# Gate broadcasts issued from SyncE's queue between the weight loads, in place of ScalarE's

**Profile.** One profiled execution on the slowest core, in us unless ns is written; L12 is line 12 of the kernel. 1 busy time (PEld: TensorE's weight loads), 2 busy tenths in 40 slices (PEclk: granted clock), 3 DMA queues, 4 the chain that ended last, 5 costly groups with the idle time before them and its releaser, 6 DMA issues.

```text
span 371.8 us, 3793 instructions
## 1 busy us (share of the span) xinstructions
PE 281.3 (76%) x1126; PEld 219.7 (59%) x1126; DVE 255.5 (69%) x380; ACT 181.5 (49%) x289; POOL 149.5 (40%) x96
## 2 busy tenths in 40 slices
PE   0848523686439969794887999629999989999982
PEld 0636322475328858582665778418877768888851
DVE  5898899969647797889979577514654664544443
ACT  1651664176014758354755766124444565454424
POOL 0010161701135943794695636323533354334300
PEclk9995958596959998998899999957999999999997
DMA  7600000201124220221112322325323142233101
GB/s 199 236 0 1 2 1 0 76 9 42 69 102 149 85 81 4 86 74 54 42 54 76 85 78 53 119 101 158 108 85 86 46 124 85 86 103 124 40 1 56
DMA packets 12929, 27.71 MB, mean 75 GB/s; under 512 B 1328, under 2 KB 4016, under 8 KB 12784
## 3 DMA queue, kind: packets, MB, share of 16 engines
q1 hardware_dynamic: 10272, 23.07, 20.3%
q10 hardware_dynamic: 2640, 4.44, 3.4%
HBM read 26.32 MB, written 1.18 MB: 74 GB/s over the span
## 4 chain that ended last, share of the span: by engine, by line
PE 41%; DVE 30%; issue 11%; ACT 7%; ACTq 6%; DMA 3%; SPq 1%; POOL 1%; DVEq 0%; POOLq 0%
PE ps L1125 21%; PE ps L1136 12%; ACTq L412 6%; ACT hh L430 3%; PE ps L1047 3%; DVE h L841 2%; DMA x<-in_xT 2%; DVE slot L758 2%; PE ps L1079 2%; DVE hl L847 2%; PE ps L1226 2%; PE ps L1086 1%; DVE slot L715 1%; DVE slot L774 1%; DVE slot L727 1%
## 5 line engine op out<-in xcount | busy, mean ns | idle before, releaser
L203 POOL TENSOR_TENSOR wlo<-raw,whi 128x768 fp32r<-128x768 f32 x48 | 94.5, 1969 | 68.8 <-ACT whi L419 68.8
L1125 PE MATMUL ps<-x2h,whi 128*128 128x512 f32 x192 | 80.9, 421 | 2.8 <-issue 2.8
L430 ACT ACTIVATE hh<-h 128x512 fp32r<-128x512 f32 x48 | 30.3, 630 | 104.2 <-DVE h L841 76.9
L1125 PE MATMUL ps<-x2l,whi 128*128 128x512 f32 x192 | 77.8, 405 | 0.0
L847 DVE TENSOR_TENSOR hl<-h,hh 128x512 fp32r<-128x512 f32 x48 | 36.7, 765 | 53.6 <-ACT hh L430 53.6
L1136 PE MATMUL ps<-hh,whi 128*128 128x512 f32 x96 | 40.4, 420 | 31.0 <-DVE hl L847 31.0
L251 POOL TENSOR_TENSOR sg<-sg,gates 128x512 f32<-128x512 f32 x24 | 36.1, 1506 | 68.7 <-ACT sg L425 54.1
L1125 PE MATMUL ps<-x2h,wlo 128*128 128x512 f32 x192 | 60.7, 398 | 2.5 <-POOL wlo L203 2.5
L841 DVE TENSOR_TENSOR h<-ps,sg 128x512 f32<-128x512 f32 x48 | 32.9, 685 | 35.6 <-PE ps L1125 28.7
L419 ACT ACTIVATE whi<-raw 128x768 fp32r<-128x768 f32 x48 | 40.3, 840 | 18.1 <-PE ps L1136 16.0
L1125 PEld LDWEIGHTS ps<-x2h,whi 128*128 128x128 f32 x192 | 37.9, 198 | 11.8 <-issue 3.4
(11 more groups left out here) (128 smaller groups left out, 389.5 us busy)
## 6 DMA issues: line engine op xcount, KB each, us to landing
raw<-in_experts SPq DMA_DIRECT2D x48, 384.0 KB, 3.0
gates<-gate_rows ACTq DMA_DIRECT2D x16, 256.0 KB
x<-in_xT SPq DMA_DIRECT2D x4, 256.0 KB, 6.1
ctx<-in_ctxT SPq DMA_DIRECT2D x1, 1024.0 KB, 10.0
wp<-in_wproj SPq DMA_DIRECT2D x1, 768.0 KB, 7.7
out<-dx SPq DMA_DIRECT2D x1, 512.0 KB, 4.0
out<-dx SPq DMA_DIRECT2D x2, 256.0 KB, 2.4
wp<-in_wproj SPq DMA_DIRECT2D x1, 256.0 KB, 6.3
```

Of the source, the lines that this page charges most:

```text
L203: nc.gpsimd.tensor_tensor(wlo[i % SLOTS][:, :], raw[i % 2][:, :], whi[i % SLOTS][:, :].bitcast(f32), ALU.subtract).then_inc(s["w_lo"], 1)
L430: nc.scalar.activation(hh[i][:, :], h[i][:, :], ACT.Copy).then_inc(s["hh"], 1)
L1125: last = mm(ps[:, 4 + 2 * i + which, :], part[w_][:, a:a + P], x_[:, k, hf * HT:(hf + 1) * HT], start=(m == 0), stop=(m == len(parts) - 1))
```

**Starting point.**

- median of 3 runs (lowest to highest): 372.41 us (372.32 to 373.43)
- profiled execution: 373.64 us, span 371.8 us
- mean granted TensorE clock: 0.898 of full speed
- PE, DVE, ACT, POOL busy: 281.3, 255.5, 181.5, 149.5 us
- chain of waits that ended last: PE 41%, DVE 30%, issue 11%, ACT 7%, ACTq 6% (all of it the gate broadcasts, L412)
- weight loads (raw), 48 of 384 KB: 3.0 us from issue to landing, median
- gate broadcasts, 16 of 256 KB: 523 / 1094 / 3045 ns per issue (least, median, most)

**Reference program.**

```python
logits = x @ router_w.T
probs = softmax(logits)
rw, sel = top_k(probs, 8); rw = rw / sum(rw)
for e in range(32):                       # w_gate, w_up: 256 x 96, w_down: 96 x 256
    w_e = sum(where(sel == e, rw, 0))     # the gate of expert e, per token
    h = silu(x @ wg[e]) * (x @ wu[e])
    acc = acc + h @ wd[e] * w_e[:, None]
x = layernorm(x + acc)
```

**Change tried.** SyncE issues the broadcasts, in its own program between two weight loads: for the first half after load 4 and ahead of load 5, for the second half after load 26 and ahead of load 27. It waits there for the write of the gate rows. The loops of loads are cut where the broadcasts stand; each load's own waits are as before. ScalarE still writes the gate rows, and goes on without waiting for that write.

```diff
-            def refill(w, row):
+            def refill(w, i, row):
+                sp.wait_ge(s["w_hi"], w - 1)
+                sp.wait_ge(s["w_lo"], w - 1)
+                sp.dma_start(raw[i][:, :], experts[ds(row, 1)].rearrange("a p n -> (a p) n")
+                             ).then_inc(s_raw[i], 16)
+
+            def load_gates(hf):
+                sp.wait_ge(s_rows, 16 * (hf + 1))
+                for gr in range(GROUPS):
+                    sp.dma_start(gates[:, hf, gr, :],
+                                 gate_rows[hf, EG * gr:EG * (gr + 1), :].unsqueeze(1).to_broadcast(
+                                     [EG, IG, HT])).then_inc(s_gates[gr], 16)
+
+            for w in range(2, 5):
+                refill(w, w % 2, w)
+            load_gates(0)
+            refill(5, 1, 5)
+            with sp.Fori(3, TILES // 2) as q:
                 for i in range(2):
-                    sp.wait_ge(s["w_hi"], w + i - 1)
-                    sp.wait_ge(s["w_lo"], w + i - 1)
-                    sp.dma_start(raw[i][:, :], experts[ds(row + i, 1)].rearrange("a p n -> (a p) n")
-                                 ).then_inc(s_raw[i], 16)
-
-            with sp.Fori(1, TILES // 2) as q:
-                refill(2 * q, 2 * q)
-            with sp.Fori(0, TILES // 2) as q:
-                refill(2 * q + TILES, 2 * q)
+                    refill(2 * q + i, i, 2 * q + i)
+            for w in range(3):
+                refill(TILES + w, w % 2, w)
+            load_gates(1)
+            refill(TILES + 3, 1, 3)
+            with sp.Fori(2, TILES // 2) as q:
+                for i in range(2):
+                    refill(2 * q + i + TILES, i, 2 * q + i)
...
                 act.wait_ge(s["gateT"], hf + 1)
                 act.dma_start(gate_rows[hf], gateT[:, :]).then_inc(s_rows, 16)
-                act.wait_ge(s_rows, 16 * (hf + 1))
-                for gr in range(GROUPS):
-                    act.dma_start(gates[:, hf, gr, :],
-                                  gate_rows[hf, EG * gr:EG * (gr + 1), :].unsqueeze(1).to_broadcast(
-                                      [EG, IG, HT])).then_inc(s_gates[gr], 16)
```

**Predicted.** VectorE was taken as near the next stage's limit in the first half, TensorE as the limit after the second broadcasts. 4.9 + 9.8 - 4.5 = 10.2 us turned 372.4 into 362.2 us, range 357.5 to 367.5.

**After the run.** Change in run time: +1.0%.

The changed kernel takes 376.27 us (median of 4, 375.11 to 378.37) against 372.37 us before: ratio 1.0104, 95% interval 1.0056 to 1.0153. It is slower, by about 3.9 us or 1.0%, where 362.2 us and a faster kernel were forecast.

The account below looks back on a forecast made before the run.

Parts of the forecast that it names:

- Freeing ScalarE in the first half: At tile 0, hh could start at about 102.0 us instead of 106.93; all 4.9 us counted as gain.
- Freeing ScalarE in the second half: At tile 22, hh could start some 12 us earlier than 247.58 us; 9.8 us counted as gain.
- TensorE's hole of 9.76 us: Around the second half's broadcasts TensorE idles for only 9.76 us, having other work; this limits the gain there.
- The ceiling of 9.8 us: Second half: the gain is at most 9.8 us, as TensorE is the limit from there on.
- The cost on SP: Second half: load 27, behind all eight broadcasts, lands at 252 to 254 us; ScalarE and tile 27's matmuls wait, 4.5 us back.
- One branch of the prediction: On SP's shared queue the gates' packets hold up the weight loads for longer: 367 us.
- A slower outcome, 375 us: Broadcasts on SP take twice as long, starving conversions after both: 4.9 + 9.8 and some 3 us back; slower 0.04.

**Why the prediction was wrong.**

**The main cause.** The weight load that is issued behind the eight broadcasts on SP's queue lands only when their packets are through: load 27 (the weights of tile 27, right behind the second block) landed 13.06 us after its issue at 250.31 us, ScalarE's conversion of it waited 17.73 us, and TensorE's projection 12.72 us. Load 5 did the same behind the first block, with a wait of 5.79 us. That gave back all that freeing ScalarE had won, and more: 376.27 us against 372.37.

**Freeing ScalarE in the first half: right in mechanism, undone later.** I expected hh of tile 0 to start 4.9 us earlier. It started 6.0 us earlier in the profile, of which some 1.5 us was there before the change acts (ScalarE copies the gate values at 91.21 us and not at 92.68), so the change won 4.6 us. I had put the cost on the next weight load at nothing, since it needs a low part that is made later anyway. Of its issue that was nearly right: GpSimd had made that low part at 105.19 us, and load 5 left at 106.02. But it landed 13.2 us after that, where I had not reckoned with any delay, and 3.0 us is usual. Counted from the copy of the gate values, hh of tile 4 came 1.3 us later than before, and hh of tile 21 2.1 us later. With only the first half changed the kernel took 374.80 us against 373.16.

**Freeing ScalarE in the second half: right, with two terms misread.** TensorE's hole of 9.76 us was to close, and it did: in the stretch from 232 to 249 us TensorE was busy for 16.05 us in place of 6.39, at a granted clock of 1.00 (2.4 GHz) in place of a mean of 0.77. I had worked out that VectorE has h ready near 235.4 us, 12 us before hh started. VectorE's own row has it ready only at 237.68:

```profile
237.00 0.68 DVE L841 TENSOR_TENSOR h<-ps,sg 128x512 f32<-128x512 f32 x1
```

So hh could gain 9.9 us there, and it gained 9.27. The ceiling of 9.8 us, on the other hand, was too low. In the kernel before, TensorE ran at the lower clock after its hole, and I had left this out:

```profile
250.07 0.63 PE L1136 MATMUL ps<-hh,wlo 128*128 128x512 f32 x1
250.50 0.63 PE L1136 MATMUL ps<-hh,whi 128*128 128x512 f32 x1
...
255.09 0.39 PE L1125 MATMUL ps<-x2h,whi 128*128 128x512 f32 x1
255.32 0.39 PE L1125 MATMUL ps<-x2l,whi 128*128 128x512 f32 x1
```

From 249 to 255 us the granted clock was 0.50 (1.2 GHz) and matmuls followed each other every 0.43 us; then it was every 0.23 us. The 14 matmuls of that stretch took 6.0 us and would have taken 3.2: an estimated 2.8 us on top of the hole. With the hole gone the clock stays at 1.00 from 232 to 255 us in the three faster kernels below, and their second halves are 12.0 to 12.5 us shorter.

**The cost on SP: the term that failed.** The prediction had load 27 leave at 249 us, land at 252 to 254, and be wanted at 247 to 249; it priced this at 4.5 us. The load left at 250.31, so the issue was well judged. ScalarE wanted it at 245.67, somewhat sooner than I thought. It landed at 263.4. The step that failed is the landing time: the 3 to 5 us that I allowed are near the page's median of 3.0 us, and that is no price for a load behind eight broadcasts. Had it landed 3 us after its issue, the conversion would have waited 7.7 us; the late landing adds 10 us to that. A price was to be had from the trace of the kernel before: 8 x 256 KB at the 103 GB/s of its broadcasts take 8 x 262,144 / 103e9 = 20.4 us, while issuing them takes 12 us, so at the last issue some 8 us of packets are still ahead. With the load's own 3 us that is an estimate of 11 us, where 13.06 were measured. In the time of the kernel the term came to about 14 us and not 4.5: from hh of tile 21 to its end the changed kernel takes 142.0 us, and 127.9 us when the nearby loads go out on the other queue. One branch of the prediction, that the packets of the gates hold up the weight loads in the shared queue, had the right mechanism and 367 us, far too small a size. A slower outcome, 375 us, was named too, but by broadcasts that take twice as long on SP. They took 12.45 and 12.62 us there, 11.92 and 11.74 on ScalarE. That this branch came out near the measured time is luck.

**Shown by taking the cause away in three ways.** With SP still issuing every broadcast and ScalarE issuing eight nearby loads on its own queue the kernel took 359.72 us. With everything on SP's queue but only three broadcasts ahead of the load, and one between each two of the next ones, it took 357.25 us. With all eight ahead of the load again, but each spread over more DMA engines, it took 353.75 us. Each was compared with the kernel before on the same chip (373.16, 373.16 and 372.70 us). That the load leaves late is not enough of an explanation: load 5 left only 0.8 us late, and its conversion still waited 5.79 us, all of it for the landing. For load 27 both counted, and all three kernels shorten both. The trace of the one with three broadcasts ahead tells the two apart: of the 13.7 us by which load 27's conversion waits less (4.07 us and not 17.73), 7.6 are the earlier issue, which the prediction had seen, and 6.0 the faster landing, which it had not.

**What each half was worth.** The profiles can be cut at the start of hh of tile 21, the last ahead of the second block. The first stretch starts at the copy of the gate values in step 0. One profile each, us:

| Kernel | first half's stretch | from hh of tile 21 to the end |
|---|---|---|
| before | 139.1 | 140.0 |
| only the second block on SP | 139.0 | 143.1 |
| only the first block on SP | 140.7 | 139.2 |
| both on SP (the change) | 141.2 | 142.0 |
| both on SP, loads near them on ScalarE's queue | 137.7 | 127.9 |
| both on SP, three broadcasts ahead of the load | 135.6 | 128.0 |
| both on SP, spread over more DMA engines | 132.3 | 127.5 |

Where two kernels have the same program in a stretch they agree within about 1 us. The change loses about 2 us in each half. Of the 13.4 and 15.9 us that the first two of the faster kernels win, about 12 lie in the second half (9.8 forecast) and 1.4 and 3.5 in the first (4.9 forecast). The last one wins 19.0 us: the same in the second half, and 6.8 us in the first. There its gates also come sooner: GpSimd's first product with them starts 3.2 us after the first broadcast's issue (98.40 after 95.22 us), where it was 5.0 us before. Its lead at tile 0 is 6.8 us as well, so all of it was kept, as I had counted on.

**That the engines are merely busy is not enough.** A load on the other queue, beside the same broadcasts, landed in 6.3 us (median of 8). In the kernel before, too, load 27 went out on SP's queue at 252.1 us beside ScalarE's broadcasts and landed 6.7 us later. Behind them in one queue it took 13.1 us.

**Why the packets are slow.** While only broadcasts run, the DMA share is 0.2 to 0.3 at about 102 GB/s; with the outer dimension of a broadcast changed from 4 to 32 it is 0.9 at above 300 GB/s. By the Trainium skill, "DMA: Bandwidth & Descriptors", section "Why a DMA increments its semaphore by 16 and not by 1", the number of engines that a DMA uses is the largest up to 16 that divides the slowest dimensions of both sides: with 4 experts outermost and 128 partitions that is 4 engines of 16. The trace agrees with its share of 0.2 to 0.3, and so does the run with 32 outermost. The same page of the Trainium skill, section "Queues, rings and completion order", says that on each engine descriptors are consumed in the ring's order, and that an engine alternates between the queues it has work for. The 13.1 us on one queue against 6.3 us on two agrees with both.

**Open.** In the second half no run has the one without the other, and the late issue and the late landing are told apart in the traces alone. The estimate of 11 us for the landing falls 2 us short, and the traces don't show where these go. The stretches of the two halves are from single profiles. What the spread broadcasts would be worth issued from ScalarE, as before, wasn't tried.

**What to carry to other kernels.**

When an issue moves to another engine, its packets move to that engine's queue: ask what is issued behind it there and when that is needed, and price the wait by the bytes ahead over their measured rate, not by the median landing time of a free queue. A long issue time can be a sign of it: the broadcasts took 0.5 us each at first and up to 4.5 us later in the block, while packets of the earlier ones were still on their way; spread over more engines they took 0.6 us each. Put a late-needed block of transfers between the urgent ones in pieces, or make it short by giving it an outer dimension that keeps more DMA engines busy. And when a hole in TensorE's work is to close, look at the matmuls behind it: if they run at the lower clock, they are part of what the hole costs.

**What the runs showed of the hardware that I had not expected.**

- A 256 KB broadcast with 4 rows outermost moves at about 103 GB/s, with the mean share of the 16 DMA engines at 0.2 to 0.3; with the 32 repeats outermost eight of them go at above 300 GB/s, and SP's eight issues take 5.05 us in place of 12.62.
- A DMA's issue is not paid at a fixed rate: three broadcasts took 1.66 us to issue with one weight load ahead of them, while single ones late in a block of eight took up to 4.45 us. It holds for what comes next, too: load 5, right behind the first block, took 2.61 us to issue, where a load takes 0.33.
- A load seems to land with its slowest part: after load 27's issue the DMA share stood at 0.8 to 0.9 for about 3 us, and the load landed 6 us after that, with the share at 0.2 for most of it.
- After 9.76 us without work TensorE ran at a granted clock of 0.50 for about 6 us, from 249 to 255 us. This added an estimated 2.8 us to the hole.
